# Causal mask of transposed attention scores by bf16 products on TensorE, one-operation layer norms and aggregated statistics

## What was changed

The GpSimd select on the exponentials is gone. The causal mask is instead added to the transposed scores on TensorE before the exponential, as a low-rank product of powers of two in bf16: the first 30 blocks of three queries ride in the rows of the existing product that subtracts the maxima (which grows from 2 to 32 rows), and the other 13 blocks are a second product with as many columns. `weigh_v` waits for the exponential alone. The scale and the shift of both layer norms are made by four small GpSimd operations, so that ScalarE applies each norm in one pass and not two; the norms move to other rounds (`norm_x` to h = 3 ahead of the exponential, half of `norm_route` to h = 7 behind it and half to h = 0 ahead of it). The seven small VectorE operations that combined the statistics are one aggregation per sequence. The maxima's copy on ScalarE comes earlier and behind the exponential, the routing is spread over two rounds, the earlier places are added by a product with the identity, and the token numbers come from a table. Declarations and renamed semaphores are left out of the diff.

```diff
 SCALE = DH ** -0.5
 STEP = 31
 DIAG = 6
+TRIO = 3
+GAP, NIL = 51, 27
+EARLY = RG - 2
+LATE = -(-P // TRIO) - EARLY
 TOK = B * L
 REGION = TOK + P
 NT = (TOK + (E_N - 1) * (P - 1)) // P + 1
...
 
         w_first = sb("w_first", [P, FIRST_W])
         w_rest = sb("w_rest", [P, 4, D])
-        masks = sb("masks", [P, 4, P], BF16)
-        cols = sb("cols", [P, GB + XW])
+        masks = sb("masks", [P, 7, P], BF16)
+        cols = sb("cols", [P, NG * GB + XW])
         row_consts = sb("row_consts", [P, 2 * D + sum(ROW_CONSTS)])
         xin = [sb(f"xin{i}", [P, GB, D]) for i in range(3)]
         xb = [sb(f"xb{i}", [P, GB, D]) for i in range(4)]
...
             load_ctx(0)
             load_x(0)
             sp.dma_start(w_rest[:], a["w_rest"]).then_inc(w_rest_in, 16)
+            for i in range(3):
+                sp.dma_start(nmr[i][:], a["mask_rows"]).then_inc(mask_in, 16)
             load_ctx(1)
             load_x(1)
             load_x(2)
...
 
             def maxima_rows(m):
 
+                if m == 0:
+                    sp.wait_ge(mask_in, 48)
                 sp.wait_ge(nm_split, m + 1)
                 if m >= 3:
                     sp.wait_ge(st_ready, 4 * (m - 2))
...
             for i in (1, 2):
                 nc.gpsimd.memset(vaug[i][:, :, :, DH:VW], 1.0).then_inc(set_by_pool, 1)
 
+            def scale_and_shift(m, b, op, before):
+
+                nc.gpsimd.tensor_scalar(b[:, 0, :], m[:, :, 1], EPS, None, ALU.add).then_inc(op, 1)
+                nc.gpsimd.tensor_scalar(b[:, 1, :], m[:, :, 0], -1.0, None, ALU.mult).then_inc(op, 1)
+                pool.wait_ge(op, before + 2)
+                nc.gpsimd.tensor_tensor(b[:, 2, :], b[:, 0, :], half[:], ALU.pow).then_inc(op, 1)
+                pool.wait_ge(op, before + 3)
+                return nc.gpsimd.tensor_tensor(b[:, 3, :], b[:, 1, :], b[:, 2, :], ALU.mult)
+
             def rstd(g):
-                pool.wait_ge(var_ready, 2 * (g + 1))
-                nc.gpsimd.tensor_tensor(lnb[:, 6, :], lnb[:, 5, :], lnb[:, 7, :], ALU.pow).then_inc(rstd_ready, 1)
+
+                pool.wait_ge(var_ready, GB * (g + 1))
+                if g >= 1:
+                    pool.wait_ge(xn_ready, GB * g)
+                scale_and_shift(mv, lnb, rstd_op, 3 * g).then_inc(rstd_ready, 1)
 
             def rstd2(g):
-                pool.wait_ge(var2_ready, 2 * (g + 1))
-                nc.gpsimd.tensor_tensor(ln2b[:, 6, :], ln2b[:, 5, :], lnb[:, 7, :], ALU.pow).then_inc(rstd2_ready, 1)
+
+                pool.wait_ge(var2_ready, GB * (g + 1))
+                if g >= 1:
+                    pool.wait_ge(xn2_ready, GB * g)
+                scale_and_shift(mv2, ln2b, rstd2_op, 3 * g).then_inc(rstd2_ready, 1)
 
             def add_bo(g):
 
...
                 nc.gpsimd.tensor_tensor(to[:], rot1[:].rearrange("p b l -> p (b l)"), rot2[:].rearrange("p b l -> p (b l)"),
                                         ALU.add).then_inc(done, 1)
 
-            def mask(r):
-
-                pool.wait_ge(exp_done, r + 1)
-                e = ex[:, r % EXB]
-                nc.gpsimd.affine_select(out=e, in_=e, pattern=[[0, 2 * HQ], [1, L]], compare_op=ALU.is_ge, fill=0.0,
-                                        base=0, channel_multiplier=-1).then_inc(mask_done, 1)
-
             def scatter(g, t):
 
                 pool.wait_ge(rowi_ready, g + 1)
+                if t == 0:
+                    nc.gpsimd.tensor_copy(xr[g % 3][:, :, 2 * D].bitcast(I32), tok[:, g * GB:(g + 1) * GB]).then_inc(tok_in_row, 1)
+                    pool.wait_ge(tok_in_row, g + 1)
                 nc.gpsimd.indirect_dma_start(rows, bass.IndirectOffsetOnAxis(ap=rowi[g % 2][:, t:t + 1], axis=0),
                                              xr[g % 3][:, t, :], None).then_inc(rows_out[g % 2], 16)
 
...
                     add_halves(g + 1, 1)
                 if h == 4 and group(g + 2, 1):
                     add_halves(g + 2, 0)
-                if 0 <= r < PAIRS:
-                    mask(r)
                 if h == 1 and group(g + 2, 1):
                     rstd(g + 2)
                 if h == 2 and group(g + 2, 1):
...
                 act.wait_ge(xT_ready, g + 1)
                 nc.scalar.activation(xT[:], bank(g, "xT"), ACT.Copy).then_inc(xT_in_sb, 1)
 
-            def x_mean(g):
+            def norm_x(g):
 
                 act.wait_ge(rstd_ready, g + 1)
                 for t in range(GB):
-                    nc.scalar.activation(xn[g % 2][:, t, :], xin[g % 3][:, t, :], ACT.Identity,
-                                         bias=lnb[:, 0, t:t + 1]).then_inc(x_mean_off, 1)
-
-            def x_scale(g):
-
-                act.wait_ge(x_mean_off, GB * g)
-                for t in range(GB):
-                    nc.scalar.activation(xn[g % 2][:, t, :], xn[g % 2][:, t, :], ACT.Copy,
-                                         scale=lnb[:, 6, t:t + 1]).then_inc(xn_ready, 1)
-
-            def route_mean(g):
+                    nc.scalar.activation(xn[g % 2][:, t, :], xin[g % 3][:, t, :], ACT.Identity, bias=lnb[:, 3, t:t + 1],
+                                         scale=lnb[:, 2, t:t + 1]).then_inc(xn_ready, 1)
+
+            def norm_route(g, ts_of):
 
                 act.wait_ge(rstd2_ready, g + 1)
-                for t in range(GB):
+                for t in ts_of:
                     nc.scalar.activation(xr[g % 3][:, t, D:2 * D], xr[g % 3][:, t, 0:D], ACT.Identity,
-                                         bias=ln2b[:, 0, t:t + 1]).then_inc(x2_mean_off, 1)
-
-            def route_scale(g):
-
-                act.wait_ge(x2_mean_off, GB * (g + 1))
-                for t in range(GB):
-                    nc.scalar.activation(xr[g % 3][:, t, D:2 * D], xr[g % 3][:, t, D:2 * D], ACT.Copy,
-                                         scale=ln2b[:, 6, t:t + 1]).then_inc(xn2_ready, 1)
+                                         bias=ln2b[:, 3, t:t + 1], scale=ln2b[:, 2, t:t + 1]).then_inc(xn2_ready, 1)
 
             def exp(r):
 
...
                 if h == 5 and group(g + 2, 1):
                     evac_xT(g + 2)
                 if t == 0:
-                    if batch(n + 1):
-                        evac_maxima(n + 1)
                     if batch(n - 2):
                         evac_o(n - 2)
                     if batch(n - 3):
                         evac_attnT(n - 3)
+                if h == 3 and group(g + 2, 1):
+                    norm_x(g + 2)
+                if h == 0 and group(g - 2):
+                    norm_route(g - 2, (2, 3))
                 if 0 <= r < PAIRS:
                     exp(r)
-                if h == 1 and group(g + 2, 1):
-                    x_mean(g + 2)
-                if h == 3 and group(g + 2, 1):
-                    x_scale(g + 2)
+                if t == 1 and batch(n + 2):
+                    evac_maxima(n + 2)
                 if h == 7 and group(g - 1):
-                    route_mean(g - 1)
-                if h == 0 and group(g - 2):
-                    route_scale(g - 2)
+                    norm_route(g - 1, (0, 1))
 
             act.wait_ge(pad_ready, 1)
             write_pads(act, range(E_N // 2, E_N))
...
                 if r % 2 == 0:
                     pe.wait_ge(nm_rows[n % 2], 32 * (n // 2 + 1))
                 for j, u, q in quads(r):
-                    two = slice(u * RG, u * RG + 2)
-                    mm(ps_t[:, j, :], ones[two, :], nmr[n % 3][two, :], start=False, stop=True,
-                       skip_group_check=True).then_inc(st_ready, 1)
+                    mm(ps_t[:, j, :], early_k[q, :], nmr[n % 3][q, :], start=False, stop=False, skip_group_check=True)
+                for j, u, q in quads(r):
+                    rest = slice(u * RG, u * RG + LATE)
+                    mm(heads(ps_t, j), late_k[rest, :], late_q[rest, :].rearrange("p (h l) -> p h l", h=1).to_broadcast((LATE, HQ, L)),
+                       start=False, stop=True, skip_group_check=True).then_inc(st_ready, 1)
 
             def weigh_v(r):
 
...
                         pe.wait_ge(v_ready, n // GB + 1)
                     if n >= 1:
                         pe.wait_ge(oT_in_sb, n)
-                pe.wait_ge(mask_done, r + 1)
+                pe.wait_ge(exp_done, r + 1)
                 for j in range(2):
                     u = 2 * half + j
                     v = vaug[n // GB % 3][:, n % GB].rearrange("p h w -> p (h w)")
...
                     pe.wait_ge(cos_done, 2 * (g + 4) + 1)
                 elif g + 4 == NG:
                     pe.wait_ge(sin_done, 2 * NG)
-                else:
+                o = ps_a[:, 0:(GB + 1) * E_N].rearrange("p (t e) -> p t e", e=E_N)
+                if g >= 1:
                     pe.wait_ge(place_read, g)
-                o = ps_a[:, 0:(GB + 1) * E_N].rearrange("p (t e) -> p t e", e=E_N)
-                mm(o[:, 0:GB, :], tri[:], oh[g % 2][:], start=True, stop=False, skip_group_check=True)
```

(103 more changed lines are left out.)

## The computation

```python
def _L0_xattn_ref(q, k, v, Wq, bq, Wk, bk, Wv, bv, Wo, bo):
    q = rotary(q @ Wq.T + bq, MAX_POS)
    k = rotary(k @ Wk.T + bk, MAX_POS)
    v = v @ Wv.T + bv
    # qh, kh, vh: (B, H, L, dh), H = 16, dh = 8
    scores = jnp.einsum('bhqd,bhkd->bhqk', qh, kh) * dh ** (-0.5)
    causal = jnp.triu(jnp.ones((L, L), scores.dtype), 1)
    scores = scores - causal * NEG_BIG
    out = jnp.einsum('bhqk,bhkd->bhqd', jax.nn.softmax(scores, axis=-1), vh)
    return out.transpose(0, 2, 1, 3).reshape(B, L, D) @ Wo.T + bo

def _L0_ffn_ref(x, W1, b1, W2, b2):
    h = jnp.mod(x_flat[:, :2].sum(axis=1).astype(jnp.int32), 8)
    sel = jnp.stack([h, jnp.mod(h + 1, 8)], axis=1)
    # for each expert e: w = 0.5 where e is in sel, else 0
    y = jnp.maximum(x_flat @ W1e + b1e, 0.0) @ W2e + b2e
    acc = acc + w[:, None] * y

x = x + _L0_xattn_ref(_layernorm(x), ctx_1024, ctx_1024, ...)   # eps 1e-5
x = x + _L0_ffn_ref(_layernorm(x), ...)
```

## Baseline

| | |
|---|---|
| time, median of 3 runs | 455.5 us (452.41 to 457.09) |
| the profiled execution | 456.94 us, span 455.2 us |
| busy over the span | TensorE 371.9 us (82%), VectorE 298.4 us (66%), ScalarE 185.4 us (41%), GpSimd 212.5 us (47%) |
| granted TensorE clock, mean | 0.925 of full speed |
| attention rounds, about | 20 to 268 us of the span |
| expert loop, about | 300 to 455 us of the span |

### One profiled run, no edit

One profiled execution on the slowest core, in us unless ns is written; L12 is line 12 of the kernel. 1 busy time (PEld: TensorE's weight loads), 2 busy tenths in 40 slices (PEclk: granted clock), 3 DMA queues, 4 the chain that ended last, 5 costly groups with the idle time before them and its releaser, 6 DMA issues.

```text
span 455.2 us, 10661 instructions
## 1 busy us (share of the span) xinstructions
PE 371.9 (82%) x3503; PEld 253.5 (56%) x3504; DVE 298.4 (66%) x798; ACT 185.4 (41%) x492; POOL 212.5 (47%) x225
## 2 busy tenths in 40 slices
PE   4696998969879879798887951059999999999992
PEld 1432443534434334244433421059999999999992
DVE  6586576978788788677774523726666666566651
ACT  1134446475544553554445432023333333344430
POOL 7334445447746566457373544303433334334432
PEclk9999799999999899889898975569999999999998
DMA  8142411324123203001010001621121111111100
GB/s 210 48 128 51 140 38 66 96 72 129 43 91 95 95 13 106 25 28 47 26 38 12 18 33 47 139 70 28 52 69 52 52 49 52 48 41 50 55 28 0
DMA packets 30486, 28.21 MB, mean 62 GB/s; under 512 B 5985, under 2 KB 25318, under 8 KB 30448
## 3 DMA queue, kind: packets, MB, share of 16 engines
q1 hardware_dynamic: 26512, 20.04, 14.9%
q0 software_dynamic: 2784, 6.32, 4.2%
q10 hardware_dynamic: 1152, 1.37, 1.5%
HBM read 15.76 MB, written 7.95 MB: 52 GB/s over the span
## 4 chain that ended last, share of the span: by engine, by line
PE 62%; POOL 11%; DVE 8%; issue 7%; ACT 7%; DMA 3%; SPq 0%; POOLq 0%; ACTq 0%; DVEq 0%
PE ps_s L675 11%; PE ps_s L827 8%; PE ps_tt L838 7%; PE ps_t L827 7%; PE ps_o L838 7%; PE ps_o L721 5%; POOL ex L427 4%; POOL rows L433 4%; PE ps_a L644 3%; DVE nmax L984 3%; ACT ex L532 3%; PE ps_s L681 2%; POOL ln2b L397 2%; PE ps_tt L740 2%; DMA xin<-in_x 2%
## 5 line engine op out<-in xcount | busy, mean ns | idle before, releaser
L427 POOL TENSOR_SCALAR_AFFINE_SELECT ex<-ex 128x1024 f32<-128x1024 f32 x64 | 69.9, 1092 | 92.6 <-ACT ex L532 92.6
L532 ACT ACTIVATE ex<-ps_t 128x1024 f32<-128x1024 f32 x64 | 65.2, 1018 | 80.9 <-PE ps_t L704 80.9
L984 DVE TENSOR_REDUCE nmax<-ps_s 128x8 f32<-128x1024 f32 x62 | 75.5, 1217 | 21.5 <-PE ps_s L681 21.4
L675 PE MATMUL ps_s<-kblk,natq 32*128 32x512 f32 x248 | 76.6, 696 | 7.7 <-DVE nmax L984 7.7
L694 PE MATMUL ps_t<-qblk,natk 32*128 32x512 f32 x256 | 78.9, 694 | 0.5 <-ACT ex L532 0.3
L721 PEld LDWEIGHTS ps_o<-ex,vaug 128*32 128x32 f32 x1024 | 25.4, 113 | 70.4 <-issue 39.4
L721 PE MATMUL ps_o<-ex,vaug 128*32 128x128 f32 x1024 | 43.5, 290 | 25.5 <-ACT oT L540 15.6
L470 POOL DMA_INDIRECT out<-qblk x39 | 49.6, 1272 | 20.8 <-POOL gate L463 13.3
L1116 DVE COPY ex<-w 128x1032 f32 x39 | 27.4, 703 | 28.4 <-issue 28.2
L463 POOL TENSOR_TENSOR gate<-lnb 128x1 f32<-128x1 f32 x39 | 7.1, 183 | 79.4 <-DVE qblk L1134 79.3
L433 POOL DMA_INDIRECT rows<-xr,rowi x32 | 32.0, 1001 | 20.7 <-DVE rowi L951 14.1
(11 more groups left out here) (141 smaller groups left out, 636.6 us busy)
## 6 DMA issues: line engine op xcount, KB each, us to landing
qblk<-rows SPq DMA_DIRECT2D x39, 128.5 KB, 2.1
w<-in_L_ffn_W SPq DMA_DIRECT2D x8, 512.0 KB
ctxb<-in_ctx SPq DMA_DIRECT2D x8, 256.0 KB, 3.3
xin<-in_x SPq DMA_DIRECT2D x8, 256.0 KB, 3.4
kblk<-natk SPq DMA_DIRECT2D x32, 64.0 KB, 2.3
qblk<-natq SPq DMA_DIRECT2D x32, 64.0 KB, 2.1
nmr<-nmt SPq DMA_DIRECT2D x64, 4.0 KB
rows<-cols SPq DMA_DIRECT2D x5, 128.5 KB, 4.1
```

Of the source, the lines that this page charges most:

```text
L427: nc.gpsimd.affine_select(out=e, in_=e, pattern=[[0, 2 * HQ], [1, L]], compare_op=ALU.is_ge, fill=0.0, base=0, channel_multiplier=-1).then ...
L532: nc.scalar.activation(ex[:, r % EXB], ps_t[:].rearrange("p b (h l) -> p (b h) l", h=HQ), ACT.Exp, scale=SCALE).then_inc(exp_done, 1)
L675: mm(heads(s_bank(p), j), natq[g % 2][q, tok], kblk[g % 2][q, :, tok], start=True, stop=False, skip_group_check=True)
L984: nc.vector.tensor_reduce(nmax[m % 2][:, half * 2 * HQ:(half + 1) * 2 * HQ], bank[:].rearrange("p b (h l) -> p (b h) l", h=HQ), AX.X, ALU. ...
```

## A guess before measuring

TensorE was taken to bound attention: about 39.5 us of work, 2.6 us of added products and some 3 us of waits make 45 per 50 us, saving 25 us, plus perhaps 2 us in the drain: 430 us, range 418 to 444 us.

## Measured

Run time went down by 6.2%.

The changed kernel took 426.5 us (median of 4 runs, 425.35 to 427.29) against 455.6 us before (452.41 to 457.09): a ratio of 0.9377, 95% interval 0.9329 to 0.9424, so 29 us less. The forecast was 430 us, in a range of 418 to 444 us.

What follows compares the result with a forecast made beforehand.

Steps and rivals of the forecast that it cites:

- a chain through GpSimd and ScalarE: In attention, exponential, select, GpSimd's power, ScalarE's mean pass and copy stall TensorE twice per group, mainly causing its missing 8.5 of 50 us.
- The reordering: In attention, each norm is asked for later than it is ready, so the chain through GpSimd should open; no separate size.
- One ScalarE pass of each norm and most small VectorE work: In the layer norms, work predicted to be removed; one 128x4 VectorE operation alone took 1.059 us.
- The 1.059 us of the one small VectorE operation: In the norm statistics, the time of one 128x4 operation, cited as an example of the small VectorE work removed.
- The second product: On TensorE, one more bf16 product per score bank, 0.20 us a pair with nothing beside it, 13 us over 64 rounds.
- The wider first product: On TensorE, the wider product with the maxima costs nothing by rows, since columns set its time.
- The clock stays up: TensorE's granted clock, 0.90 from 150 to 200 us, stays up without stalls, making 41.5 us about 39.5 (estimate).
- The sum: Per 50 us of attention, 45 us remain: 5 us gained, 25 us over 248 us of attention.
- the drain into the expert loop: Between attention and the unchanged expert loop, a gain of perhaps 2 us.
- the forecast's 42.1 in 50: TensorE's work per 50 us of attention: about 39.5 us at the higher clock plus 2.6 us of added products.
- the waits that stay: In attention, some 3 us per 50 us of TensorE waits that remain, for maxima against one score bank.
- The other side: TensorE's stalls move to maxima and exponential, clock stays 0.90, only added products show: 462 us; slower by over 1%: 0.04.

## Afterwards

### Why the prediction was right, and where its reasons were not

The main cause of the gain is that the GpSimd select left the engine's in-order list, in which the power for each layer norm stood behind it. Before, the select of a round waited for the round's exponential, the power waited for the select, ScalarE waited for the power, and TensorE waited for the copies that ScalarE makes next. With nothing but the order of select and power exchanged in the two rounds that make a norm, the old kernel went from 455.4 to 429.4 us. With the select replaced by TensorE products and nothing else changed it took 422.1 us; with everything else changed and the select kept, 459.1 us; with both parts, 426.5 us.

1. *TensorE bounds attention and stands still because of a chain through GpSimd and ScalarE, twice in each group of 8 rounds.* Right. ScalarE's waits for GpSimd, 22.7 us between 60 and 230 us, went to none, and TensorE's idle time between 20 and 200 us from 25.1 to 5.1 us. In the middle of attention a group went from 30.9 to 26.6 us.

2. *The reordering asks for each norm later than it is ready, so it helps to open that chain.* This step failed. The norm, statistics and routing part alone gained nothing (459.1 against 455.4 us, ratio 1.0076, interval 1.0028 to 1.0124). Asking for the first norm two rounds later did remove its wait (11.0 to 0.9 us in 5 groups). But the routing norm still stood behind a select, and four operations of 0.23, 0.23, 1.04 and 0.20 us took the place of one of 1.04 us, so that its wait grew from 11.7 to 16.1 us. A new wait of TensorE for the one-hot rows came to 8.1 us in 5 groups. With the mask on TensorE, the norm part costs 4.4 us: 422.1 us without it, 426.5 us with it.

3. *One ScalarE pass of each norm and most small VectorE work are removed.* They are, but the runs show no gain from it. With the mask part alone all that work is still there, and the kernel takes 422.1 us; the whole change with only its one-hot rows made a round earlier lacks that work and takes 422.2 us. The 1.059 us of the one small VectorE operation that the forecast named was not its own work: it takes 0.156 us when no select runs beside it; see the last section.

4. *The second product costs its 0.20 us in each of 64 rounds, 13 us.* Right in kind and too high: without it the changed kernel took 416.8 us, so it costs 9.7 us, or 0.15 us a round. In some rounds TensorE then waits for others instead: for the one-hot rows 5.2 us in place of 3.4, for the maxima (1.22 us each, against one score bank) 2.8 us in place of 0.8, between 60 and 230 us. The wider first product costs nothing, as forecast: a product of 32 rows took 374 ns in the changed kernel, and one of 2 rows 376 ns with the select back and the norms' operations ahead of it, both at a granted clock of 0.99 to 1.00 from 20 to 200 us.

5. *The clock stays up when the stalls go.* Right. It was 0.96 and 0.93 in the two stretches and became 1.00 in both. In the old kernel, behind a stall that ended at 153.4 us, the granted clock was 0.50 from 155.3 to 157.4 us, and there the two pairs of score products took 1.15 and 0.84 us in the chain; in an undisturbed round they take 0.63 and 0.42 us. The second is twice as long, which is the lower of the clock's two levels, 1.2 against 2.4 GHz.

6. *The sum: 5 us in each 50, 25 us over attention, 2 us in the drain into the expert loop, 430 us.* Nearly right, and a little low. The two profiled executions differ by 31.6 us (the medians by 29). Of this, 26.9 us lie between the first and the last exponential (225.8 us before, 198.9 us after), 6 in each 50. The groups in the middle gained more than that, 4.3 us of 30.9 or 7 in each 50; those at the ends gained less. TensorE's work there came out as forecast: 48.70 us busy in 50 make 25.9 us in a group of 26.6 us, and the forecast's 42.1 in 50 make 26.0 us in one of 30.9 us. What was sized too high is the waits that stay, 0.7 us a group and not 1.9. The drain gained more than its 2 us: from the last exponential to the first expert tile it took 38.7 us before (262.8 to 301.5) and 34.1 us after (235.8 to 269.9). The same list shows there: before, two scatters, the last select and the power stood on GpSimd ahead of ScalarE's norm, which waited 3.23 us. From the placing of the rows of the last group but one on, nothing changed (27.6 and 27.7 us).

7. *The other side: the stalls move to the maxima and the exponential and the clock stays at 0.90, 462 us.* It did not come: the clock went to 1.00, and TensorE's waits for maxima and exponential together are 1.0 us between 60 and 230 us. Its figure does not follow from its terms either, since 455.5 us and 13 us of products are 468 us.

The norm part's 4.4 us are TensorE's wait for the one-hot rows. Making them in the round before, and nothing else, gave 422.2 us, and the wait (3.4 us in 6 groups) left the list. The product with the identity that adds the earlier places, 0.41 us per group, stays in that run, so it is not what costs.

Exchanging the order does not free the old kernel of all that the selects cost. With the norm part in and no second product in either, the kernel took 434.9 us with the selects (norms' operations ahead of them) and 416.8 us without: 18 us for the 64 selects. The kernel before agrees: with the order exchanged it took 429.4 us, with the selects replaced 422.1 us, and that pays for the second product (9.7 us in the changed kernel) as well. Part of it is the same list: with the order exchanged, ScalarE still waits 7.3 us in 5 groups for the routing norm, whose power stands behind the select of the round before and two scatters. How the rest divides between that wait, VectorE's longer small operations and the way of each round through the select stays open.

### What to carry to other kernels

An engine that works in order makes each operation wait for all that the operations ahead of it wait for. So look for a short operation that others need (here a 128x4 power of 1.04 us) behind one that waits for another engine, and try to exchange the two before anything is rewritten: moving two calls gave 26 us, where the whole change gave 29. Where the profile names no cause for a wait of the bounding engine, lay the timelines of all engines beside it: 9.9 us of TensorE's 23.4 us of waits between 60 and 230 us stood as "issue" here. Run each part of a change alone: the norm part of this one cost 4.4 us on top of the mask part, and its cause was one step that had been moved into the round that uses its result.

### What the runs showed of the hardware

A small VectorE operation on two SBUF operands took several times longer while a select ran on GpSimd. In the kernel before, this subtraction of 128x4 numbers started 0.04 us behind a select and ended with it, and the next operation of the same size and kind took 0.15 us:

```profile
146.02 1.08 POOL L427 TENSOR_SCALAR_AFFINE_SELECT ex<-ex 128x1024 f32<-128x1024 f32 x1 [0.82 <-ACT ex L532]
146.06 1.06 DVE L869 TENSOR_TENSOR ln2b<-stats 128x4 f32<-128x4 f32 x1
...
147.04 0.15 DVE L870 TENSOR_TENSOR ln2b<-stats 128x4 f32<-128x4 f32 x1
```

The mean of that subtraction, 60 to 230 us, in the kernel before and in the run with the mask part alone:

```profile
L869 DVE TENSOR_TENSOR ln2b<-stats 128x4 f32<-128x4 f32 x5 | 5.3, 1059 | 0.0
```

```profile
L869 DVE TENSOR_TENSOR ln2b<-stats 128x4 f32<-128x4 f32 x7 | 1.1, 156 | 0.1
```

It fell from 1059 to 156 ns; the comparison with the thresholds took 1073 ns with the norm part alone and 423 ns in the changed kernel. The Trainium skill, "SBUF — State Buffer", section "Who interferes with whom", says that a VectorE instruction with two inputs in SBUF contends with a GpSimd instruction that reads SBUF, and that the order of issue decides which of the two is blocked. The traces agree: the select came first, the long form lasts about as long as a select (1092 ns), and the maxima, which have one input and read it from PSUM, stay at 1217 ns with selects and 1224 ns without. Yet this lengthening was not the main cost, since with the order of select and power exchanged the subtraction still took 1059 ns and the kernel 429.4 us.
